# Two GNN layers on one core: whole-block transfers into 16 slots, x and u in two halves, the bias added from row 8 on

**Trace summary.** The page is one execution under the profiler, slowest core; times in us unless marked ns, Lnnn a source line. Parts: engine busy times, 40 slices in busy tenths (PEclk is TensorE's granted clock), DMA queues, the critical chain, the costliest instruction groups (busy, mean ns, idle before and its releaser), DMA issues.

```text
span 954.6 us, 10490 instructions
## 1 busy us (share of the span) xinstructions
PE 914.5 (96%) x4480; PEld 348.6 (37%) x4480; DVE 141.7 (15%) x301; ACT 23.7 (2%) x52; POOL 33.7 (4%) x31
## 2 busy tenths in 40 slices
PE   2888899999999999999999999999999999999998
PEld 0112232333444444443344423443434444443444
DVE  6310101101010101010010100100100200200223
ACT  2100000000000000000000000000000000000000
POOL 7600000000000000000000000000000000000000
PEclk9999999999999999999999999999999999999999
DMA  9999999999999899989999899899899999999992
GB/s 326 410 409 409 409 410 409 409 410 388 410 380 396 297 408 368 381 289 395 361 328 367 291 328 382 333 365 390 315 355 410 364 381 403 368 366 409 409 394 76
DMA packets 98349, 351.00 MB, mean 368 GB/s; under 512 B 10960, under 2 KB 11504, under 8 KB 98304
## 3 DMA queue, kind: packets, MB, share of 16 engines
q1 hardware_dynamic: 98208, 350.27, 95.6%
q0 software_dynamic: 96, 0.07, 0.1%
HBM read 348.19 MB, written 2.10 MB: 367 GB/s over the span
## 4 chain that ended last, share of the span: by engine, by line
PE 83%; DMA 13%; SPq 4%; issue 0%; DVE 0%; DVEq 0%
PE banks L473 45%; PE row_sums L467 37%; DMA blocks<-in_adj 13%; SPq L280 3%; PE turned L526 1%; PE turned L513 1%; SPq L273 0%; SPq L274 0%; DVE rows L429 0%; DVEq L195 0%
## 5 line engine op out<-in xcount | busy, mean ns | idle before, releaser
L467 PE MATMUL row_sums<-blocks,features 128*64 128x512 f32 x2048 | 689.6, 598 | 34.1 <-DMA blocks<-in_adj 31.9
L473 PE MATMUL banks<-blocks,features 128*64 128x512 f32 x2048 | 673.5, 592 | 2.8 <-DMA blocks<-in_adj 2.8
L467 PEld LDWEIGHTS row_sums<-blocks,features 128*64 128x64 f32 x2048 | 213.2, 137 | 327.9 <-issue 238.9
L473 PEld LDWEIGHTS banks<-blocks,features 128*64 128x64 f32 x2048 | 224.9, 137 | 262.4 <-issue 259.6
L419 DVE TENSOR_TENSOR acc<-acc,banks 128x512 f32<-128x512 f32 (+1 forms) x87 | 59.7, 686 | 713.5 <-PE banks L473 640.0
L342 ACT ACTIVATE sums_sb<-row_sums 128x512 f32<-128x512 f32 x16 | 9.6, 597 | 777.7 <-PE banks L473 431.7
L308 POOL TENSOR_SCALAR acc<-acc 128x512 f32<-128x512 f32 (+1 forms) x9 | 18.8, 2092 | 0.8
L393 DVE TENSOR_TENSOR rows<-rows,turned 128x256 f32<-128x256 f32 x16 | 6.7, 421 | 79.8 <-PE turned L513 79.8
L513 PEld LDWEIGHTS turned<-fold,sums_sb 128*64 128x64 f32 x256 | 10.8, 138 | 8.5 <-issue 8.5
L513 PE MATMUL turned<-fold,sums_sb 128*64 128x64 f32 x256 | 10.5, 222 | 0.0
L526 PEld LDWEIGHTS turned<-pair_w,acc 128*64 128x64 f32 x128 | 7.9, 137 | 3.8 <-issue 3.8
(11 more groups left out here) (25 smaller groups left out, 43.1 us busy)
## 6 DMA issues: line engine op xcount, KB each, us to landing
blocks<-in_adj SPq DMA_DIRECT2D x656, 512.0 KB, 7.8
out<-rows SPq DMA_DIRECT2D x8, 256.0 KB, 2.0
rows<-in_x SPq DMA_DIRECT2D x7, 256.0 KB, 6.8
acc<-in_u SPq DMA_DIRECT2D x7, 256.0 KB, 6.7
rows<-in_x SPq DMA_DIRECT2D x2, 128.0 KB, 2.2
acc<-in_u SPq DMA_DIRECT2D x2, 128.0 KB, 2.5
pair_w<-in_w POOLq DMA_DIRECT2D x2, 16.0 KB, 3.7
bias<-in_b POOLq DMA_DIRECT2D x1, 32.0 KB, 5.5
```

The lines of the kernel that those rows point to most:

```text
L467: return nc.tensor.matmul(row_sums[at, s % 2, :], features[:, k * TILES + j, 0:D], tile_of(parts, j), start=first and t.n == row_first[s][ ...
L473: return nc.tensor.matmul(banks[at, t.sum.bank, :], features[:, t.k * TILES + j, D:2 * D], tile_of(parts, j), start=t.n == t.sum.first and ...
```

**Old kernel.**

| | before |
|---|---|
| median of 3 runs | 955.76 us |
| the profiled execution: time, span | 956.43 us, 954.6 us |
| TensorE matmul busy | 914.5 us (96%) |
| VectorE, ScalarE, GpSimd busy | 141.7, 23.7, 33.7 us |
| granted TensorE clock, mean | 1.0 of full speed |
| moved by DMA | 351.00 MB, mean 368 GB/s |
| TensorE idle ahead of line 467, put down to block transfers | 31.9 us |
| the chain that ended last | PE 83%, DMA 13%, SPq 4% |

**Reference program.**

```python
# x (8192, 64), adj (8192, 8192), u (8192, 64), W (64, 64), b (64,), all float32
h = maximum(layernorm(x), 0)
x = x + adj @ (h * (u >= 0.1) / 0.9)     # layer 1
h = maximum(layernorm(x), 0)
x = x + adj @ (h @ W) + b                # layer 2
```

**Patch.** A block comes in one transfer of 1 MB into one of 16 slots (`PARTS` 1), and TensorE waits for the whole of it and frees it as a whole. `KEPT` goes from 3 to 2, so that fewer blocks stay for layer 2 and 12 more are loaded a second time (340 block loads where there were 328). x and u come in two halves each, and a group of rows waits for the half in which it lies (`HALF_OF`). The bias is loaded by GpSimd when row 7 has been summed; row 8 adds it to rows 0 to 8 in one operation, and each later row to itself.

```diff
-PARTS = 2
+PARTS = 1
 PART_TILES = TILES // PARTS
 PAIRS = BLOCKS // 2
 
-KEPT = 3
-SLOTS = 33
+KEPT = 2
+SLOTS = 16
 ...
+HALF = N // P // 2
+HALF_OF = [k0 * TILES // HALF for k0, _ in GROUPS]
 GROUP_OF = {k: g for g, (k0, k1) in enumerate(GROUPS) for k in range(k0, k1)}
+BIAS_ROW = 8
 ...
-            for g in range(len(GROUPS)):
-                t = group_tiles(g)
-                sp.dma_start(rows[:, t, :], x[:, t, :]).then_inc(x_arrived[g], 16)
-                sp.dma_start(u_sb[:, t, :], u[:, t, :]).then_inc(u_arrived[g], 16)
+            for n in range(2):
+                t = slice(n * HALF, (n + 1) * HALF)
+                sp.dma_start(rows[:, t, :], x[:, t, :]).then_inc(x_arrived[n], 16)
+                sp.dma_start(u_sb[:, t, :], u[:, t, :]).then_inc(u_arrived[n], 16)
 ...
-            pool.dma_start(bias[:, :], b.rearrange("(a n) -> a n", a=1).to_broadcast([P, D]))\
-                .then_inc(weights_arrived, 16)
 ...
-                pool.wait_ge(u_arrived[g], 16)
+                pool.wait_ge(u_arrived[HALF_OF[g]], 16)
 ...
+            pool.wait_ge(part_used, PARTS * (max(row_last[BIAS_ROW - 1]) + 1))
+            pool.dma_start(bias[:, :], b.rearrange("(a n) -> a n", a=1).to_broadcast([P, D]))\
+                .then_inc(bias_arrived, 16)
 ...
-                dve.wait_ge(x_arrived[g], 16)
+                dve.wait_ge(x_arrived[HALF_OF[g]], 16)
 ...
-                if s == 0:
-                    dve.wait_ge(weights_arrived, 48)
-                nc.vector.tensor_tensor(mine, mine, bias[:, :].unsqueeze(1).to_broadcast(shape), ALU.add)\
-                    .then_inc(biased, 1)
+                if s == BIAS_ROW:
+                    dve.wait_ge(bias_arrived, 16)
+                if s >= BIAS_ROW:
+                    since = rows[:, slice(0 if s == BIAS_ROW else s * TILES, (s + 1) * TILES), :]
+                    nc.vector.tensor_tensor(since, since, bias[:, :].unsqueeze(1).to_broadcast(
+                        [P, since.shape[1], D]), ALU.add).then_inc(biased, 1)
 ...
-                    dve.wait_ge(biased, BLOCKS)
+                    dve.wait_ge(biased, BLOCKS - BIAS_ROW)
```

More of the change, by code:

```diff
@@ L232, in bass_gnn @@
         block_arrived = [sem(f"block_arrived{n}") for n in range(SLOTS)]
-        x_arrived = [sem(f"x_arrived{n}") for n in range(len(GROUPS))]
-        u_arrived = [sem(f"u_arrived{n}") for n in range(len(GROUPS))]
+        x_arrived = [sem(f"x_arrived{n}") for n in range(2)]
+        u_arrived = [sem(f"u_arrived{n}") for n in range(2)]
         weights_arrived = sem("weights_arrived")
+        bias_arrived = sem("bias_arrived")
         cleared = sem("cleared")
@@ L519, in turn_pair @@
                 if n == 0:
-                    pe.wait_ge(weights_arrived, 48)
+                    pe.wait_ge(weights_arrived, 32)
                 pe.wait_ge(turned_taken, BLOCKS + n - 1)
```

**Estimate beforehand.** Transfers were taken to bound the kernel until about 166 us and TensorE afterwards. The terms -1.5 - 2.5 + 0.9 + 0.2 gave about -2.9 us, 952.9 us, range 947 to 959.

**Effect.** Run time went down by 1.2%.

| | before | after |
|---|---|---|
| median of 4 runs | 956.25 us | 945.04 us (944.83 to 945.29) |
| span of the profiled execution | 954.6 us | 943.2 us |
| moved by DMA | 351.00 MB | 363.54 MB |

The kernel is faster: the ratio is 0.988 (95% interval 0.9859 to 0.99), a gain of 11.2 us.

A forecast was written before the change was run, and what follows sets the result against it.

The forecast's parts named there:

- KEPT 2 reloads 12 more blocks ... so I count 0.2 us: Block reloads: 12.6 MB more, 31 us at 409 GB/s, against about 70 us idle transfer capacity from 250 to 900 us; 0.2 us lost.
- busy almost throughout: TensorE from 250 us on, with transfers at 362 to 366 GB/s; taken as the bound after the transfer-bound start.
- If a signal costs a third of that: Block transfers up to 166 us: half the completion signals, each a third of 146 ns, save about 2.5 us.
- With four of 1 MB I expect 1.5 us: First 12 us, 246 GB/s behind 18 loads of x and u: four 1 MB loads gain 1.5 us.
- The last block used later, 0.9 us: The last block TensorE waits for is used one half later, four matmuls: 0.9 us lost.
- the bias, nothing: Row 8: a bias add of at most 3.7 us replaces one of 0.415 us on mostly idle VectorE; no cost.
- The strongest way to slower: Added reloads in stretches without slack, with whole-block slots: TensorE waits 2 us in each of four rows, about 961 us; slower 0.20.

**Why the prediction was right in direction and too small.**

The change saves 11.2 us (956.25 to 945.04 us, ratio 0.988, 0.9859 to 0.99), because three of its parts gain and one loses a little. The largest are the 8 KB runs of the whole-block transfers, 4.6 us, and `KEPT` 2, which ends TensorE's waits in mid-run, 3.5 us by medians and 4.9 us by spans; x and u in four loads bring 3.2 us. One part after the other, in us, by the spans of the profiled executions and by the medians:

| part | forecast | by spans | by medians | spans from |
|---|---|---|---|---|
| `KEPT` 2 instead of 3 | +0.2 | -4.9 | -3.5 | 954.6 to 949.7, alone in the kernel before |
| 8 KB runs in the block transfers | not seen | -4.6 | -4.8 | 947.8 to 943.2, 4 KB runs put back |
| fewer completion signals | -2.5 | 0 | 0 | rate stays 409 GB/s with half the signals |
| x and u in four loads | -1.5 | -3.2 | -3.0 | 946.4 to 943.2, small loads put back |
| waiting for whole blocks | +0.9 | +1.3 | +1.0 | 949.7 to 951.0 |
| bias from row 8 on | 0 | 0 | 0 | no loss after row 4 |

The parts add up: the kernel that has only `KEPT` 2, whole blocks and the new bias has a span of 951.0 us, and from there to 943.2 us are 7.8 us, which is 4.6 + 3.2 as measured by putting each back alone. The spans sum to -11.4 us and the medians to -10.3; they differ mostly in the kernel before, whose median was 955.27 to 956.25 us in three sets of runs.

**"KEPT 2 reloads 12 more blocks ... so I count 0.2 us" was the step that failed most.** It looked at the bytes that `KEPT` 2 adds and not at the slots that it sets free. `KEPT` 2 alone took the kernel before from 955.27 to 951.73 us. That kernel waited in mid-run for blocks while transfers had room: around the longest of these waits, from 540 to 570 us, they carried 304 GB/s, where 409 flow when they bind. By the plan, up to 14 of its 16.5 block slots were taken by kept blocks. With `KEPT` 2 at most 9 are taken, 12.6 MB more are moved, and TensorE is never idle from 200 to 880 us. With `KEPT` back at 3 in the changed kernel the time is 983.34 us, with 28.6 us of waits after 200 us; so the rest of the change loses 27 us without `KEPT` 2. With `KEPT` 2 and 11 slots for 16 it is 1055.25 us, with 76.4 us of waits. So too few slots are enough to make such waits. That they alone made those of the kernel before, and not also the other order of loads that `KEPT` brings, is argued from this and not shown. The prediction had the sign of it in its own rows: 248.75 busy of 250 us and 397.77 of 400 us are 3.5 us of idle time, which it called "busy almost throughout". The waits cost more than the idle time shows: two pairs of rows with equal numbers of matmuls differ by 1.45 and 3.30 us, 4.75 together.

**"If a signal costs a third of that" failed too: a gain in the transfers came, but from another cause.** The prediction shared the queues' time evenly among all packets, 146 ns each (its own division gives 143), and gave a signal a third. In the records of the trace a signal takes 9.7 ns, a packet of 4 KB 163.2 and one of 8 KB 313.9 ns. With 1 MB transfers of 4 KB runs, hence half the signals but packets as before, the rate from 60 to 150 us is 409 GB/s; with 8 KB runs it is 421, and the time 4.8 us less (949.86 to 945.04 us). That 2.5 us were forecast for the signals, where 4.6 came from the longer runs, is luck. (The 2.5 does not follow either: 1.7 us in 90 make about 3 in 166.) The Trainium skill's "DMA: Bandwidth & Descriptors" says in "Anatomy of one DMA — SWDGE (gpsimd) path" that writing the semaphore is next to free on trn2. These transfers take another path, and there too the signals are cheap, 9.7 ns each, and half of them change no rate. The same page of the Trainium skill, in "Why small descriptors are slow (HBM only)", gives each packet a fixed overhead of about three cycles. Here 12.5 ns were saved by each pair of packets that became one, at 4 KB; how much of this is such an overhead no run shows.

**"With four of 1 MB I expect 1.5 us" was right in its mechanism and too small.** The prediction gave no working for the 1.5 us. The first 12 us carry 330 GB/s with large loads and 240 with small ones, 1.08 MB, which is 2.6 us at 421 GB/s; the measured 3.2 us are near that. Eighteen loads hold the issuing queue for 10.4 us before the first block, four for 3.0 us. The first features are ready later with large loads, and that costs nothing, since the first rows hang on blocks.

**The last block used later, 0.9 us, and the bias, nothing**, held: 1.3 us by spans and 1.0 by medians, all lost by row 4, and no loss behind it. The strongest way to slower, new waits from the added reloads, did not come: with `KEPT` 2 the transfers reach 396 GB/s from 250 to 500 us and TensorE has no wait there.

The size went wrong by a factor of four. The largest piece of this has its root in counting what the change adds and removes in bytes and packets, and not what a released slot lets the queue do earlier; the next is the length of the runs, which the prediction did not look at.

**What to carry to other kernels.**

Where an engine waits for transfers while these run below the rate that they reach elsewhere, look for what keeps the next load from being issued: a buffer that is held for a later use can cost more than loading its data a second time, as long as transfers have room. While transfers bind, try longer runs per partition before fewer completion signals, and see how long a row of small loads holds the queue before the first large one is issued. Idle time of a few microseconds on the bounding engine is a term of the sum: compare rows of equal work to find its full price.

**What the runs showed of the hardware.**

The rate of the block transfers depends on the run's length even at 4 KB: 409 GB/s with 4 KB, whether a transfer moves 512 KB or 1 MB, and 421 with 8 KB in transfers of 1 MB. And TensorE's granted clock fell in the changed kernel with `KEPT` back at 3, after it had been idle for want of blocks (us, PE busy, granted clock, DMA share, GB/s):

```profile
540.00:545.00 5.00, 5.00 (x26) 1.00 1.00 372
545.00:550.00 5.00, 5.00 (x40) 1.00 0.79 279
550.00:555.00 5.00, 4.74 (x23) 1.00 0.54 210
555.00:560.00 5.00, 0.39 (x2) 0.78 0.61 210
560.00:565.00 5.00, 5.00 (x14) 0.53 0.02 3
```

Nearly idle from 555 to 560 us, it was granted 0.53 of full speed in the next 5 us, nearly all of it the lower level of 1.2 GHz, and did 14 matmuls there instead of 26, as from 540 to 545 us. So a long wait for a block can be paid for twice. How much that was can be estimated from stretches of 5 us after 200 us, TensorE's busy time in each weighted by the share of the clock that was missing: about 6 us with `KEPT` back at 3, beside 28.6 us of waits, and about 14 us with 11 slots, beside 76.4 us.
